# Selection matmuls on 128 rows, and a new order of band, x halves and context in the prologue

**Trace summary.** One profiled execution on the slowest core, in us unless ns is written; L12 is line 12 of the kernel. 1 busy time (PEld: TensorE's weight loads), 2 busy tenths in 40 slices (PEclk: granted clock), 3 DMA queues, 4 the chain that ended last, 5 costly groups with the idle time before them and its releaser, 6 DMA issues.

```text
span 137.3 us, 2482 instructions; the slowest of 8 cores (136.5 to 137.3 us)
## 1 busy us (share of the span) xinstructions
PE 133.2 (97%) x983; PEld 77.5 (56%) x983; DVE 89.9 (66%) x180; ACT 50.5 (37%) x85; POOL 23.5 (17%) x40
## 2 busy tenths in 40 slices
PE   6999999999999999999999999999999999999993
PEld 1567945556484656746446457456554646464562
DVE  2454999964886998998898598646570545245031
ACT  3180979586207807030953920404030103001000
POOL 3269888000020001020202022000200000000000
PEclk9999999999999999999999999999999999999999
DMA  3999999999999999709830834714053300012022
GB/s 64 216 294 295 323 287 270 281 304 288 300 343 291 275 357 269 176 4 167 226 70 0 153 69 86 130 25 149 9 88 64 136 24 0 0 45 108 0 81 76
DMA packets 6843, 21.77 MB, mean 159 GB/s; under 512 B 880, under 2 KB 1264, under 8 KB 6832
## 3 DMA queue, kind: packets, MB, share of 16 engines
q1 hardware_dynamic: 5360, 17.17, 39.9%
q0 software_dynamic: 1296, 4.33, 17.1%
q10 hardware_dynamic: 176, 0.11, 0.3%
HBM read 19.51 MB, written 2.10 MB: 157 GB/s over the span
## 4 chain that ended last, share of the span: by engine, by line
PE 81%; DVE 13%; issue 3%; ACT 1%; DVEq 0%; ACTq 0%
PE acc L859 51%; PE gat L853 7%; PE acc L883 7%; PE mix L932 4%; PE mix L915 4%; DVE w L542 3%; PE mix L1003 2%; DVE xc L724 2%; PE acc L948 2%; PE gat L948 2%; DVE act L570 1%; DVE al L585 1%; DVE xp L552 1%; ACT ah L409 1%; DVE res L662 1%
## 5 line engine op out<-in xcount | busy, mean ns | idle before, releaser
L859 PE MATMUL acc<-w,ah 128*128 128x512 f16 (+2 forms) x272 | 68.2, 367 | 0.0
L859 PE MATMUL acc<-w,al 128*128 128x512 f16 (+2 forms) x136 | 40.1, 366 | 0.0
L859 PEld LDWEIGHTS acc<-w,ah 128*128 128x128 f16 x272 | 24.6, 98 | 21.7
L542 DVE SCALAR_TENSOR_TENSOR w<-stage,w 128x1160 f16<-128x1160 f32 (+1 forms) x16 | 21.3, 1365 | 1.4 <-ACT w L394 1.4
L409 ACT ACTIVATE ah<-act 128x512 f16<-128x512 f32 x16 | 9.6, 629 | 33.4 <-DVE act L576 20.0
L859 PEld LDWEIGHTS acc<-w,al 128*128 128x128 f16 x136 | 12.7, 98 | 12.7
L394 ACT ACTIVATE w<-stage 128x1160 f16<-128x1160 f32 (+1 forms) x16 | 17.9, 1160 | 0.1
L853 PE MATMUL gat<-w,ah 128*128 128x136 f16 (+1 forms) x128 | 16.2, 223 | 0.2 <-DVE w L542 0.2
L853 PEld LDWEIGHTS gat<-w,ah 128*128 128x128 f16 x128 | 10.9, 98 | 5.5 <-DVE w L542 0.7
L915 PEld LDWEIGHTS mix<-band,xp 128*128 128x128 f16 x192 | 12.3, 105 | 1.9 <-issue 1.1
L915 PE MATMUL mix<-band,xp 128*128 128x128 f16 x192 | 12.8, 231 | 0.2 <-DVE act L570 0.2
(11 more groups left out here) (120 smaller groups left out, 139.3 us busy)
## 6 DMA issues: line engine op xcount, KB each, us to landing
stage<-w_l_dram SPq DMA_DIRECT2D x8, 580.5 KB, 11.5
stage<-w_l_dram SPq DMA_DIRECT2D x8, 580.0 KB, 11.0
res<-b_l_dram POOLq DMA_DIRECT2D x8, 512.0 KB, 6.6
res<-x_dram SPq DMA_DIRECT2D x4, 512.0 KB, 16.2
out_dram<-res SPq DMA_DIRECT2D x7, 256.0 KB, 2.5
xc<-x_conv_dram SPq DMA_DIRECT2D x3, 516.0 KB, 7.4
stage<-lora_b_dram SPq DMA_DIRECT2D x2, 512.0 KB, 5.5
xc<-x_conv_dram SPq DMA_DIRECT2D x2, 258.0 KB, 5.0
```

What stands on the lines that cost most here:

```text
L542: return nc.vector.scalar_tensor_tensor(out=dst, in0=full, scalar=scale, in1=high, op0=ALU.mult, op1=ALU.subtract).then_inc(done, 1)
L859: nc.tensor.matmul(sums(n, c0, c1), operand(n, a, k), w[:, k, b, c0:c1], start=(k == 0 and i == 0), stop=False)
```

**Starting point.**

| what | before |
|---|---|
| time, median of 3 runs | 139.92 us (139.91 to 140.29) |
| profiled execution, its own time | 139.41 us |
| its span, slowest core | 137.3 us (cores 136.5 to 137.3) |
| TensorE busy | 133.2 us, 97% of the span |
| VectorE busy | 89.9 us, 66% |
| ScalarE busy | 50.5 us, 37% |
| GpSimd busy | 23.5 us, 17% |
| chain of waits | TensorE 81%, VectorE 13%, issue 3% |

**Computes.**

```
out = conv1d(x, weight, pad=4, groups=4)          # x (64,64,1024), weight (64,16,9)
out = out + einsum('nd,od->no', c, c_weight)[:, :, None] + bias[None, :, None]
x = x + ffn0(out)          # x @ W_base.T + b, plus top-2 of 8 experts of rank 16
x = x + ffn1(mix(x))       # mix: a 64x64 matrix per batch, blended from 8 kernels
```

**Patch.**

`pairs` and `sel` get 128 rows instead of 32, the added ones filled with zeros by GpSimd (rows 32 to 63 of `pairs`) and VectorE (rows 64 to 127). ScalarE copies the band ahead of the first half of x. VectorE copies the low band ahead of the first low half of x, puts the side bias behind it, and takes over the second low half of x from GpSimd. Two of the warm-up matmuls on TensorE are gone, and two early steps of layer 0 change places.

```diff
-        pairs = sb("pairs", [2 * CG, 2, SPAN, CH], F16)
-        sel = sb("sel", [2 * CG, P + PH - 2], F16)
+        pairs = sb("pairs", [P, 2, SPAN, CH], F16)
+        sel = sb("sel", [P, P + PH - 2], F16)
...
 # GpSimd (the two affine_select on sel now on sel[0:2 * CG, :])
+            nc.gpsimd.memset(pairs[2 * CG:4 * CG, :, :, :], 0.0).then_inc(s_pad[0], 1)
+            pool.wait_ge(s_pad[0], 1)
             nc.gpsimd.memset(onesh[:, :], 1.0).then_inc(s_ones, 1)
...
-            split_x(0, 1)
             split_x(1, 0)
             split_x(1, 1)
...
 # ScalarE
+            band_high(0)
+            band_high(1)
             split_x(0, 0)
             context_high()
-            band_high(0)
-            band_high(1)
             split_x(0, 1)
...
 # VectorE (pair_high and pair_low now write pairs[0:2 * CG, ...])
             nc.vector.memset(warm, 0.0).then_inc(s_warm, 1)
+            nc.vector.memset(pairs[4 * CG:P, :, :, :], 0.0).then_inc(s_pad[1], 1)
             pair_high()
             pair_low()
-            side_bias()
-            split_x(0, 0)
             band_low(0)
             band_low(1)
+            split_x(0, 0)
+            side_bias()
+            split_x(0, 1)
             context()
...
 # TensorE
             def spread_band(part):
                 pe.wait_ge(s_sel, 1)
+                pe.wait_ge(s_pad[0], 1)
+                pe.wait_ge(s_pad[1], 1)
                 pe.wait_ge((s_pair_h, s_pair_l)[part], 1)
...
             warm_up(5)
             spread_band(0)
             spread_band(1)
-            warm_up(2)
             conv(0, (0,))
             context()
             conv(0, (1,))
             conv(1)
-            for n, k, i in ((0, 0, 0), (0, 0, 2), (0, 0, 1), (0, 1, 0), (0, 1, 2)):
+            for n, k, i in ((0, 0, 0), (0, 0, 2), (0, 1, 0), (0, 0, 1), (0, 1, 2)):
                 first(n, k, i)
```

More of the change, by code:

```diff
@@ L180, in adaln_ffn @@
         s_sel = sem("s_sel")
+        s_pad = [sem(f"s_pad{i}") for i in range(2)]
         s_pair_h = sem("s_pair_h")
@@ L321, in _ @@
             pool.wait_ge(s_sel0, 1)
-            nc.gpsimd.affine_select(out=sel[:, :], in_=sel[:, :], compare_op=ALU.not_equal, fill=1.0,
+            nc.gpsimd.affine_select(out=sel[0:2 * CG, :], in_=sel[0:2 * CG, :], compare_op=ALU.not_equal, fill=1.0,
                                     base=PH - 2, pattern=[[-1, P + PH - 2]], channel_multiplier=PH)\
@@ L738, in pair_high @@
                     dve.wait_ge(s_pair[i], 16)
-                nc.vector.tensor_scalar(pairs[:, 0, :, :], pair[:, :, :], S_CONV, None, ALU.mult).then_inc(s_pair_h, 1)
+                nc.vector.tensor_scalar(pairs[0:2 * CG, 0, :, :], pair[:, :, :], S_CONV, None, ALU.mult).then_inc(s_pair_h, 1)
             def pair_low():
                 dve.wait_ge(s_pair_h, 1)
-                low(pairs[:, 1, :, :], pair[:, :, :], pairs[:, 0, :, :], S_CONV, s_pair_l)
+                low(pairs[0:2 * CG, 1, :, :], pair[:, :, :], pairs[0:2 * CG, 0, :, :], S_CONV, s_pair_l)
             def band_low(b):
```

**Outcome.** The kernel now needs 1.3% less time.

| what | before | after |
|---|---|---|
| time, median of 4 runs each | 140.05 us (139.91 to 140.29) | 138.22 us (137.72 to 138.88) |
| ratio, 95% interval | | 0.987 [0.9824, 0.9917] |
| profiled execution, its own time | 139.41 us | 138.41 us |
| its span, slowest core (all cores) | 137.3 us (136.5 to 137.3) | 136.2 us (134.4 to 136.2) |
| second measurement, beside the experiments | 139.93 us | 137.57 us (137.48 to 137.95), ratio 0.9838 [0.9821, 0.9854] |

A forecast was written before the change was run, and what follows sets the result against it. TensorE was taken to bound the kernel from 16.4 us, so prologue savings reach the end nearly whole. Lift starting at about 11.7 instead of 13.0 us saves 1.3 us; forecast 138.6 us, range 137.6 to 139.6.

The forecast's parts named there:

- TensorE bounds the kernel from 16.4 us on: After the serial prologue TensorE hardly stands still, so a microsecond saved in the prologue should reach the end nearly whole.
- Thin matmuls hold the clock down: In the spreading, 32-row matmuls keep TensorE at 1.2 GHz; zeros in the other rows cost the same columns.
- The zero fills: Before the spreading: the fills end before the filter is there, by about 3.2 us against 3.5.
- The rise comes about as the spreading ends, near 8 us: TensorE's clock rises there rather than past 11 us; the spreading's 2.29 + 2.34 us stay; lift 1.3 us earlier.
- The prediction's other branch: The clock rises during the spreading itself; band and low halves come some 0.8 us earlier; gain 2.1 us.
- The two warm-up matmuls between the spreading and the convolution go, 1.03 us: First convolution half then starts near 7.9 us; without an earlier clock rise, the lost warm-up is worth about 0.7 us.
- VectorE's work sets the start of lift: Second band copy, low half of x (1.18 us), bias, second low half, context: lift at about 11.7 instead of 13.0.
- The strongest way to be slower: Clock low through the second convolution: 48 matmuls cost 2.5 us more, less 1.3, 141.1 us; slower in all 0.06.

**Why the prediction held, and where a step of it missed.**

The change made the kernel faster by 1.83 us (140.05 to 138.22 us, ratio 0.987 [0.9824, 0.9917]). **The main cause is TensorE's clock: with 128 rows in the sixteen matmuls that spread the filter over 128 partitions (the spreading), it rises from 1.2 to 2.4 GHz while they run, between 4 and 7 us from the start on the eight cores, instead of between 10.5 and 12 us.** The second eight spreading matmuls, the same columns in both, took 2.33 to 2.34 us before and 1.25 to 1.81 us after; the first 24 convolution matmuls had taken 2.38 to 2.77 us before, mostly at 1.2 GHz. With the 128 rows alone put into the kernel before, it took 137.72 us against 139.93, ratio 0.9851 [0.9834, 0.9868]; with the whole change but the spreading on 32 rows again, 139.42 us, 0.996 [0.9944, 0.9976].

That 138.22 us lies so near the forecast of 138.6 us is in part luck. One step, told below, put the gain too low, and the longer first measurement goes with late data on one core. The second measurement of the same kernel, 137.57 us, lies just below the forecast's range of 137.6 to 139.6 us.

- *TensorE bounds the kernel from 16.4 us on, so time saved in the prologue reaches the end.* Held. With the 128 rows alone the second convolution (that of the second of the kernel's eight steps) started 1.46 us earlier on core 4 (13.01 to 11.55) and that core's span fell by 1.2 us (136.5 to 135.3); on core 3 it was 2.53 and 2.2 us.
- *Thin matmuls hold the clock down; zeros in the other rows let it rise at no cost in columns.* Held, by both runs above. While the clock was low the first eight spreading matmuls took 2.29 us with 32 rows and 2.29 us with 128 (core 4). The Trainium skill, "TensorE: Matmul & The Clock Gate", Part 2 (the fill step), says that throughput is purely the number of columns fed in; this trace agrees. The zero fills ended in time, by 3.13 us, but the spreading started at 3.61 to 3.65 us, where it had started at 3.45 to 3.59 us before.
- *The rise comes about as the spreading ends, near 8 us.* This is the step that failed. It came during the spreading, on all eight cores, so that the 2.29 and 2.34 us of the two groups of eight did not stay: on core 7 they took 1.52 and 1.25 us. The prediction's other branch, a rise within the spreading worth 2.1 us, was the one that happened: 1.83 us here, 2.36 us when the same kernel was measured again (137.57 against 139.93 us). The forecast took its 1.3 us from the rise at the end of the spreading, and so 138.6 us lay above both measurements.
- *The two warm-up matmuls between the spreading and the convolution go, 1.03 us.* Their price was read at the low level. At the high level the two take 0.43 us together (7.47 to 7.90 us on core 4), and with both put back the kernel took 137.71 us against 137.57 without them, intervals overlapping: they only filled a wait for VectorE. Where the clock stays low, taking them away can be worth something: with the 32-row spreading the convolution started at 7.96 instead of 8.68 us, and that kernel, with the new orders in it too, took 0.5 us less than the kernel before.
- *VectorE's work sets the start of lift (VectorE's move of the convolution out of TensorE's accumulator), at about 11.7 us.* The chain was the right one and the size too long on cores whose data came in time: lift began at 10.5 to 11.5 us on seven cores after, and at 12.2 on the eighth. VectorE's subtraction that makes the low float16 half of x was put at 1.18 us, which had itself been read beside a GpSimd operation (6.00 to 7.04 us); it took 1.15 to 1.68 us while GpSimd worked at the same time, and 0.69 us alone.
- *The strongest way to be slower, a clock that stays low through the second convolution.* It did not happen on any core: those 48 matmuls take 2.85 us before and after.
- *What was not foreseen:* on core 3 of the profiled run x and the conditioning landed some 2 us later than before, and this core set the span of 136.2 us while seven others ended at 134.4 to 135.5 us. In the second measurement's profile core 3 was not late and the time was 137.57 us. The longer times of the first measurement go with longer spans of core 3 (135.9 to 136.6 us in three of four runs), but only one of these has a trace.

The rest of the change (the new order of the copies of the filter band, the x halves and the context term, the missing warm-ups and the two exchanged steps) added nothing that can be measured once the rows were there: 0.9838 [0.9821, 0.9854] with it, 0.9851 [0.9834, 0.9868] without. On core 4 the traces of the first measurement and of the rows alone show the two sides: with the new order the second convolution starts 0.44 us later (11.99 against 11.55 us), because VectorE's low half of x now stands beside a subtraction of GpSimd's; without it TensorE stands 0.43 us at 15.82 us for VectorE's low half of the first weights, and in the changed kernel this core has no such wait. That the exchange of the two early steps removes it is argued and not shown. From the start of the second convolution to the end of the span core 4 takes 123.2 us after and 123.5 us before (135.2 - 11.99, 136.5 - 13.01). The rows with that exchange alone were not tried.

**What to carry to other kernels.**

Read the clock level from how long matmuls of known width take, not from whether TensorE is busy: 6.6 us of almost unbroken work, most of it on 32 rows, left it at 1.2 GHz here. Where the first matmuls of a kernel contract over few rows, fill the operands up to 128 rows with zeros on engines that are idle; it costs no columns and brought 2.2 us here. Before a warm-up matmul is counted as a cost, look at what TensorE would be waiting for in its place.

**What the runs showed of the hardware that was not expected.**

- In these runs the number of rows that the spreading matmuls contract over decided when the clock rose. Spreading on 32 rows: the rise came after 17 of the 48 matmuls of the first convolution at the earliest (10.5 us) and after 46 at the latest (13.7 us). Spreading on 128 rows, three quarters of them zeros: the rise came within the sixteen spreading matmuls, on each of eight cores in four of four profiles. The Trainium skill, "TensorE: Matmul & The Clock Gate", Part 1, says that the throttled clock is the default and that activity releases it; the trace agrees for a start at the low level, and 32-row matmuls back to back did not release it here.
- The profile's granted clock reads 1.00 through all of this, also where 128 columns take 107 ns from start to start (56 ns later); only the durations show the level.
- GpSimd and VectorE subtractions that overlap: 0.69 us for VectorE alone, 1.61 us when it starts 0.10 us behind GpSimd's 1.16 us, ending 0.55 us after it. Where VectorE's came first it kept its 0.69 us. The Trainium skill, "SBUF — State Buffer", section "SBUF: two separate sides", describes the port pair they share as an exclusive lock, held for a whole instruction; the end of VectorE's row behind GpSimd's agrees with that.
